# Softmax sums gathered into one 128x128 tile, inverted there, and spread back by picking products

## The diff under test

The sums of one pair are 2 heads x 512 queries, 1024 numbers. `total` now gathers them in a 128x128 tile: four column groups of 32 partitions, each the product of a half matrix of ones (16 columns of ones and 16 of zeros, then the other way round) with 128 queries of one head, two products added per group. VectorE inverts that 128x128 tile in one instruction into `over_sum`. A new step, `spread_sums`, makes four products of 128x128 with `sum_row`, whose columns pick one row for each head; they put the inverted sums on all partitions of bank 3, and `normalise` reads them there, from PSUM instead of SBUF. In the loop, `spread_sums(p - 1)` stands behind `weigh(p, 1)` on TensorE, and `normalise(p - 1)` now stands ahead of the last `max_tile` on VectorE. `max_rows` and the last `total` wait for `norm` instead of `recip`. `sum_row` is loaded once with the plain weights.

```diff
-                    for hh, r in enumerate(heads):
-                        ins = mm(ps[r, 3, :], ones[:], acc[p % 2][:, T * hh:T * hh + T])
+                    for half in range(2):
+                        for g in range(4):
+                            at = T * (g // 2) + P * (2 * (g % 2) + half)
+                            ins = mm(ps[32 * g:32 * g + 32, 3, 0:P], half_ones[:, half], acc[p % 2][:, at:at + P],
+                                     start=half == 0, stop=half == 1)
                     ins.then_inc(s["sum"], 1)
+
+                def spread_sums(p):
+                    pe.wait_ge(plain_in, PLAIN_IN)
+                    pe.wait_ge(s["recip"], past(s["recip"]) + p + 1)
+                    for q in range(TT):
+                        ins = mm(ps[:, 3, tok[q]], sum_row[:, q], over_sum[:])
+                    ins.then_inc(s["rsum"], 1)
...
                     weigh(p, 1)
+                    if p >= 1:
+                        spread_sums(p - 1)
                     score(p, 3)
...
                 if begin_next:
-                    beside()
+                    beside(range(2))
+                spread_sums(last)
+                if begin_next:
+                    beside(range(2, 2 * TT))
                 project_chunk(NC - 1).then_inc(s["proj"], 1)
...
-                def reciprocal(p, half):
...
-                    c = slice(T // 2 * half, T // 2 * half + T // 2)
-                    v.reciprocal(over_sum[:, c], ps[:, 3, c]).then_inc(s["recip"], 1)
+                def reciprocal(p):
...
+                    v.reciprocal(over_sum[:], ps[:, 3, 0:P]).then_inc(s["recip"], 1)
...
-                    v.tensor_tensor(ZT[p], ZT[p], over_sum[:], ALU.mult).then_inc(s["norm"], 1)
+                    v.tensor_tensor(ZT[p], ZT[p], ps[:, 3, :], ALU.mult).then_inc(s["norm"], 1)
```

More of the change, by code:

```diff
@@ L42 @@
     "mt_A": PAIRS - 1, "mrow_A": PAIRS - 1, "score_A": TT * PAIRS, "prob_A": TT * PAIRS, "padd_A": (TT - 1) * PAIRS,
-    "pv_A": TT * PAIRS, "z_A": PAIRS, "sum_A": PAIRS, "recip_A": 2 * PAIRS, "norm_A": PAIRS, "proj_A": 1,
+    "pv_A": TT * PAIRS, "z_A": PAIRS, "sum_A": PAIRS, "recip_A": PAIRS, "rsum_A": PAIRS, "norm_A": PAIRS, "proj_A": 1,
     "v_mm_E": 10, "v_act_E": 5, "v_dve_E": 5, "ctx_mm_E": 1, "ctx_hi_E": 1, "ctx_lo_E": 1,
@@ L47 @@
     "score_E": SLOTS * PAIRS, "prob_E": SLOTS * PAIRS, "padd_E": (SLOTS - 1) * PAIRS, "pv_E": SLOTS * PAIRS,
-    "z_E": PAIRS, "sum_E": PAIRS, "recip_E": 2 * PAIRS, "norm_E": PAIRS, "proj_E": 1,
+    "z_E": PAIRS, "sum_E": PAIRS, "recip_E": PAIRS, "rsum_E": PAIRS, "norm_E": PAIRS, "proj_E": 1,
     "v_mm_next_A": 2 * TT, "v_act_next_A": 2 * TT, "qk_mm_next_A": 4, "qk_hi_next_A": 4, "qk_lo_next_A": 4,
@@ L94, in build @@
                     ("downF", [P, EXP + 1, 2, P]), ("rC", [P, EXP]), ("rF", [P, EXP]))}
-        ones, lift = sb("ones", [P, DH]), sb("lift", [P, P], F32R)
+        half_ones, sum_row, lift = sb("half_ones", [P, 2, 32]), sb("sum_row", [P, TT, P]), sb("lift", [P, P], F32R)
         bqB, bkB, bD, lnE = sb("bqB", [P, 1]), sb("bkB", [P, 1]), sb("bD", [P, 3]), sb("lnE", [P, 4])
@@ L107, in build @@
         minus_max, ctx_max = sb("minus_max", [P, TT, 2, DH]), sb("ctx_max", [P, 2, TT])
-        over_sum = sb("over_sum", [P, T])
+        over_sum = sb("over_sum", [P, P])
         lg, biased, top, idxf, oh1, oh2, tmp, comb = (sb(n, [P, TT, EXP]) for n in
@@ L191, in build @@
         next_x, x_split, x_split_hi = sig("next_x_loaded"), sig("next_x_split"), sig("next_x_hi")
-        PAIR = "qk_mm qk_hi qk_lo max negmax mt mrow score prob padd pv z sum recip norm proj"
+        PAIR = "qk_mm qk_hi qk_lo max negmax mt mrow score prob padd pv z sum recip rsum norm proj"
         att = {"A": sigs("A", PAIR), "E": sigs("E", PAIR + " v_mm v_act v_dve ctx_mm ctx_hi ctx_lo cmax cneg negall resid")}
@@ L208, in build @@
         first_loads += [(plain_w[n][:], a[n]) for n in small]
-        plain_loads = [(t[:], a[n]) for n, t in plain_w.items() if n not in small] + [(spread[:], a["spread"]), (att_wo[:], a["woA"])]
+        plain_loads = [(t[:], a[n]) for n, t in plain_w.items() if n not in small] + [(spread[:], a["spread"]), (sum_row[:], a["sum_row"]), (att_wo[:], a["woA"])]
         def batch_inputs(one):
@@ L274, in _ @@
             nc.vector.memset(negm[:], 0.0).then_inc(const_ok, 1)
-            nc.vector.memset(ones[:], 1.0).then_inc(const_ok, 1)
+            for half in range(2):
+                nc.vector.memset(half_ones[:, half, 16 * half:16 * half + 16], 1.0).then_inc(const_ok, 1)
+                nc.vector.memset(half_ones[:, half, 16 - 16 * half:32 - 16 * half], 0.0).then_inc(const_ok, 1)
             nc.vector.memset(minus_max[:], 0.0).then_inc(const_ok, 1)
@@ L281, in _ @@
                                                op0=ALU.mult, op1=ALU.subtract).then_inc(w_lo, 1)
-            dve.wait_ge(const_ok, 8)
+            dve.wait_ge(const_ok, 11)
             for hh in range(2):
@@ L638, in max_rows @@
                     if p >= 2:
-                        pe.wait_ge(s["recip"], past(s["recip"]) + 2 * (p - 1))
+                        pe.wait_ge(s["norm"], past(s["norm"]) + p - 1)
                     for q in range(TT):
@@ L679, in total @@
                     if p == PAIRS - 1:
-                        pe.wait_ge(s["recip"], past(s["recip"]) + 2 * p)
-                    for hh, r in enumerate(heads):
-                        ins = mm(ps[r, 3, :], ones[:], acc[p % 2][:, T * hh:T * hh + T])
-                    ins.then_inc(s["sum"], 1)
+                        pe.wait_ge(s["norm"], past(s["norm"]) + p)
+                        pe.wait_ge(plain_in, PLAIN_IN)
+                    for half in range(2):
+                        for g in range(4):
+                            at = T * (g // 2) + P * (2 * (g % 2) + half)
+                            ins = mm(ps[32 * g:32 * g + 32, 3, 0:P], half_ones[:, half], acc[p % 2][:, at:at + P],
+                                     start=half == 0, stop=half == 1)
+                    ins.then_inc(s["sum"], 1)
+                def spread_sums(p):
+                    pe.wait_ge(plain_in, PLAIN_IN)
+                    pe.wait_ge(s["recip"], past(s["recip"]) + p + 1)
+                    for q in range(TT):
+                        ins = mm(ps[:, 3, tok[q]], sum_row[:, q], over_sum[:])
+                    ins.then_inc(s["rsum"], 1)
                 def project_chunk(c):
@@ L767, in attention @@
                         pe.wait_ge(h["negmax"], past(h["negmax"]) + TT)
-                        pe.wait_ge(s["recip"], past(s["recip"]) + 2 * (PAIRS - 1))
+                        pe.wait_ge(s["norm"], past(s["norm"]) + PAIRS - 1)
                         head_rows(h, 3)
@@ L777, in attention, with next_values @@
                 if begin_next:
-                    beside()
+                    beside(range(2))
+                spread_sums(last)
+                if begin_next:
+                    beside(range(2, 2 * TT))
                 project_chunk(NC - 1).then_inc(s["proj"], 1)
-            def next_values():
+            def next_values(groups):
                 h = next_head
@@ L784, in next_values @@
                 pe.wait_ge(att["E"]["prob"], past(att["E"]["prob"]) + (TT + 1) * PAIRS)
-                for g in range(2 * TT):
+                for g in groups:
                     one_value(h, TT, g, (0, 1, 6, 7), split=False)
@@ L1289, in max_tile @@
                     v.tensor_reduce(minus_max[:, q, :, 0], ps[:, 6:8, :], AX, ALU.max, negate=True).then_inc(s["negmax"], 1)
-                def reciprocal(p, half):
[L1292 to L1295, removed]
-                    c = slice(T // 2 * half, T // 2 * half + T // 2)
-                    v.reciprocal(over_sum[:, c], ps[:, 3, c]).then_inc(s["recip"], 1)
+                def reciprocal(p):
+                    dve.wait_ge(s["sum"], past(s["sum"]) + p + 1)
+                    if p >= 1:
+                        dve.wait_ge(s["rsum"], past(s["rsum"]) + p)
+                    v.reciprocal(over_sum[:], ps[:, 3, 0:P]).then_inc(s["recip"], 1)
                 def normalise(p):
-                    dve.wait_ge(s["recip"], past(s["recip"]) + 2 * p + 2)
+                    dve.wait_ge(s["rsum"], past(s["rsum"]) + p + 1)
                     dve.wait_ge(s["z"], past(s["z"]) + p + 1)
-                    v.tensor_tensor(ZT[p], ZT[p], over_sum[:], ALU.mult).then_inc(s["norm"], 1)
+                    v.tensor_tensor(ZT[p], ZT[p], ps[:, 3, :], ALU.mult).then_inc(s["norm"], 1)
                 for p in range(PAIRS):
@@ L1314, in attention @@
                     if p >= 1 and nk == TT:
-                        reciprocal(p - 1, 0)
+                        reciprocal(p - 1)
                     elif nk == TT:
@@ L1326, in attention @@
                         head_max(h, 1)
-                    if p >= 1:
-                        reciprocal(p - 1, 0 if nk > TT else 1)
+                    if p >= 1 and nk > TT:
+                        reciprocal(p - 1)
                     if ahead:
```

(15 more changed lines are left out.)

## The computation

```python
# stage A: w_q, w_k, w_v are (16, 128, 64); x is (4, 512, 128)
scores  = einsum('bhqk,bhmk->bhqm', q, k) * scale
weights = softmax(scores, axis=-1)
z       = einsum('bhqm,bhmk->bhqk', weights, v)
out     = x + z.transpose(0, 2, 1, 3).reshape(b, s, 16 * 64) @ w_o
# stage E: the same over the 512 + 77 keys of cat(norm(ctx), norm(x)), queries from norm(x)
```

## Where the time went without the edit

| | |
|---|---|
| median of three runs | 1875.04 us |
| profiled execution, its own time | 1872.28 us |
| its span | 1871.0 us |
| TensorE matmul busy | 1647.6 us, 88% |
| VectorE busy | 1373.4 us, 73% |
| GpSimd busy | 832.8 us, 45% |
| ScalarE busy | 809.2 us, 43% |
| chain that ended last, by engine | TensorE 69%, VectorE 17%, ScalarE 5% |
| granted TensorE clock, mean | 0.943 |

### Profiler output for the unedited kernel

One profiled execution on the slowest core, in us unless ns is written; L12 is line 12 of the kernel. 1 busy time (PEld: TensorE's weight loads), 2 busy tenths in 40 slices (PEclk: granted clock), 3 DMA queues, 4 the chain that ended last, 5 costly groups with the idle time before them and its releaser, 6 DMA issues.

```text
span 1871.0 us, 24131 instructions
## 1 busy us (share of the span) xinstructions
PE 1647.6 (88%) x9156; PEld 980.6 (52%) x9156; DVE 1373.4 (73%) x2243; ACT 809.2 (43%) x1363; POOL 832.8 (45%) x526
## 2 busy tenths in 40 slices
PE   2998878999997787899998878899999887879988
PEld 1446636545446545544545644654554564465455
DVE  4795686786886688688696679668779667867844
ACT  3442373544542264344452437344445245624421
POOL 0554352664654244266455324246645442516630
PEclk9999957999999899899999989899999998989999
DMA  9000230010001210001000220000100022000000
GB/s 347 1 1 1 81 66 13 1 66 15 1 1 49 64 35 1 19 1 68 12 1 1 80 45 23 19 1 1 68 12 1 1 80 56 12 6 1 1 1 6
DMA packets 32354, 58.92 MB, mean 31 GB/s; under 512 B 20284, under 2 KB 25968, under 8 KB 29680
## 3 DMA queue, kind: packets, MB, share of 16 engines
q1 hardware_dynamic: 32240, 57.39, 9.4%
HBM read 45.84 MB, written 11.53 MB: 31 GB/s over the span
## 4 chain that ended last, share of the span: by engine, by line
PE 69%; DVE 17%; ACT 5%; issue 3%; POOL 2%; DMA 1%; SPq 1%; DVEq 0%; ACTq 0%; POOLq 0%
PE ps L527 66%; ACT arena L1141 2%; DVE negm L1507 2%; PE ps L641 2%; PE ps L830 1%; DVE x L1412 1%; DVE arena L1456 1%; POOL rstd L428 1%; DVE arena L1380 1%; DMA arena_r<-k_scratch 1%; DVE over_sum L1297 1%; DVE stats L1182 1%; ACT arena L1055 1%; DVE arena L1446 1%; DVE minus_max L1289 1%
## 5 line engine op out<-in xcount | busy, mean ns | idle before, releaser
L450 POOL TENSOR_TENSOR arena<-arena 128x1024 f32<-128x1024 f32 x224 | 543.6, 2427 | 415.0 <-ACT arena L1055 397.0
L527 PE MATMUL ps<-arena_r 64*128 64x512 f32 (+3 forms) x2744 | 554.3, 435 | 40.6 <-DMA arena_r<-k_scratch 26.6
L1055 ACT ACTIVATE arena<-ps 128x1024 f32<-128x1024 f32 (+1 forms) x288 | 294.9, 1024 | 371.9 <-PE ps L527 371.9
L527 PEld LDWEIGHTS ps<-arena_r 64*128 64x128 f32 (+2 forms) x2744 | 261.3, 188 | 332.4 <-issue 141.1
L1289 DVE TENSOR_REDUCE minus_max<-ps 128x2 f32<-128x1024 f32 x224 | 269.4, 1203 | 111.9 <-PE ps L527 111.8
L527 PE MATMUL ps<-arena 128*64 128x512 f32 (+1 forms) x1152 | 298.9, 616 | 0.0
L1297 DVE RECIPROCAL over_sum<-ps 128x256 f32<-128x256 f32 x128 | 221.7, 1740 | 89.5 <-PE ps L527 89.5
L1141 ACT ACTIVATE arena<-ps,negm 128x512 f32<-128x512 f32 x256 | 174.3, 703 | 100.1 <-DVE negm L1507 100.0
L1507 DVE TENSOR_REDUCE negm<-ps 128x1 f32<-128x512 f32 x256 | 166.2, 679 | 52.1 <-PE ps L527 52.0
L497 POOL TENSOR_TENSOR arena<-arena,ident 128x512 f32<-128x512 f32 x64 | 81.4, 1271 | 207.4 <-ACT arena L1141 150.1
L428 POOL TENSOR_TENSOR rstd<-veps,neg_half 128x2 f32<-128x2 f32 (+1 forms) x52 | 35.3, 694 | 236.4 <-DVE veps L1191 236.4
(11 more groups left out here) (221 smaller groups left out, 2303.6 us busy)
## 6 DMA issues: line engine op xcount, KB each, us to landing
att_w<-w_scratch SPq DMA_DIRECT2D x7, 3072.0 KB, 10.4
arena_r<-q_scratch SPq DMA_DIRECT2D x16, 256.0 KB
arena_r<-k_scratch SPq DMA_DIRECT2D x32, 128.0 KB
w_scratch<-arena_r SPq DMA_DIRECT2D x1, 3072.0 KB, 11.3
w_scratch<-att_w SPq DMA_DIRECT2D x1, 3072.0 KB, 21.0
att_wo<-woA_dram SPq DMA_DIRECT2D x4, 512.0 KB, 3.3
att_wo<-woE_dram SPq DMA_DIRECT2D x4, 512.0 KB, 11.8
q_scratch<-arena SPq DMA_DIRECT2D x8, 192.0 KB, 2.8
```

The costliest lines, as they stand in the source:

```text
L450: nc.gpsimd.tensor_tensor(acc[p % 2][0:r], first[0:r], pt[(nk * p + k) % SLOTS][0:r], ALU.add).then_inc(s["padd"], 1)
L527: return pe.matmul(out, lhsT, rhs, start=start, stop=stop, skip_group_check=True)
L1055: nc.scalar.activation(pt[i % SLOTS][0:n].rearrange("p (hh t) -> p hh t", hh=2), ps[0:n, 0:2, :], ACT.Exp).then_inc(s["prob"], 1)
```

## On the chip

Change in run time: +1.3%.

The kernel after takes 1897.49 us, the median of four runs (1895.18 to 1901.59), against 1874.83 us before (four runs). The ratio is 1.0129, with a 95% interval from 1.0114 to 1.0144: slower by 1.3%, or 22.7 us. The profiled executions differ by as much: spans of 1893.9 and 1871.0 us, 22.9 us apart.

What follows compares the result with a forecast made beforehand. TensorE was taken to set the pace, with VectorE's work mostly off the path. 27 us more for 59 pairs, less 8.5 at stage ends and 4.5 in stages A, made 14 us more: 1889 us, between 1870 and 1904.

Steps and rivals of the forecast that it cites:

- a sum of 14 us: Whole kernel: 27 us more for 59 pairs, less 8.5 at stage ends, less 4.5 of TensorE idle time in stages A.
- TensorE paces the loops and VectorE's relief is off the path: Stage A: TensorE busy 99.61 of 103.00 us, VectorE 84.05; of some 155 us less VectorE busy time, little is waited for.
- 4.5 us for such waits in the four stages A: Stages A: a third of TensorE's 3.39 us idle time in each may vanish with the VectorE load, 4.5 us over four.
- the size of the net TensorE cost of a pair: 56 loop pairs and 3 in front of a next batch: 0.45 us more each, 27 us for 59.
- 0.94 us for the spread: Between two scores on TensorE: eight added 128-column instructions take 0.94 us, from 48 of them taking 5.62 us.
- 0.39 for the shorter sum: The sum on TensorE: sixteen short instructions take 0.64 us where four took 1.03, so 0.39 us less a pair.
- 0.1 hidden: Slot before the next score, which ScalarE releases just as the weighing ends: perhaps 0.1 us of the spread is hidden.
- The five stage ends with no work of a next batch beside them: TensorE idles 3.11 us there; shorter reciprocal and sum, less the spread, give about 1.7 us each, 8.5 in all.
- The way to the other side that was named: Slot before the score hides 0.6 us: loops gain nothing or lose 3, ends give 13, about 1864 us; faster had 0.15.

## Looking back

### Why the prediction was right, and where its sizes were off

The forecast was slower, 1889 us within 1870 to 1904, by a sum of 14 us; measured were 22.7 us more, 1897.49 us.

**The main cause: the spread lies on TensorE's path with its full length.** In each pair eight more TensorE instructions stand between a weighing and the next score, and they hold that score back by 1.08 us (from 1.01 to 2.09 us between the two), where the shorter sum saves 0.28. The 56 pair steps of the loops (a step runs from one pair's sums to the next pair's) grew by 40.3 us in all. With one of the four spread products left, and every wait and place as in the changed kernel, the delay became 0.42 us, a typical pair step fell from 13.12 to 12.44 us in stage A and from 15.58 to 14.91 in stage E, and the ratio to the kernel before from 1.0129 to 0.9932.

**That TensorE paces the loops and VectorE's relief is off the path was right.** With the kernel before changed in nothing but its reciprocals, from 256 to 64 columns each, VectorE lost 153 us of reciprocals, and the 56 pair steps became 3.1 us shorter (776.8 to 773.7), 0.10 us each in stage A and nothing in stage E. The forecast had 4.5 us for such waits in the four stages A.

**The step that failed is the size of the net TensorE cost of a pair**: 0.94 us for the spread, less 0.39 for the shorter sum, less 0.1 hidden, 0.45 us. It is 1.08 less 0.28, 0.80 us. In stage E a typical pair step grew by 0.78; in stage A, where the relief of VectorE takes 0.10 off again, by 0.71. Three parts were off:

- The spread costs 1.08 us and not 0.94. The 0.94 was the steady rate of a long row of such products. Each instruction does take about 0.11 us, but the first ones bring some 0.2 us with them, as the kernel with one spread product shows (0.42 us for two instructions).
- Nothing of it was hidden. Before the change ScalarE's exponential ended just as the weighing did, so the score followed at once (exponential done at 508.49 us, score from 508.60 in the trace before); a spread between them only delays the score.
- The shorter sum saves 0.28 to 0.30 us and not 0.39. Its own step in TensorE's timeline did fall by 0.39 us, from 0.96 (515.30 to 516.26) to 0.57 (509.55 to 510.12), but it starts 1.87 us behind the weighing of two key tiles where the old one started after 1.77. In the kernel before with the shorter sum alone, a pair step of stage E fell by 0.28 to 0.30 us, one of stage A by 0.17 on average. That stage A gets the full 0.28 in the changed kernel was not measured by itself; it is what its 0.71 us leave (1.08 less 0.28 less 0.10 is 0.70).

Together the loops cost 40.3 us more and the three ends with a next batch's work beside them 0.64 us each (from 10.25 to 10.89 us between weighing and next score), 1.9 us: 42.2 us where the forecast, its 4.5 us of vanished waits taken off, had 22.5.

**The five stage ends with no work of a next batch beside them** gave 1.41 us each (6.99 to 5.58 us), 7.1 in all; the forecast had 1.7 and 8.5, where its own terms give 1.9 (3.37 less 0.9, plus 0.39, less 0.94). With the measured sizes they give 1.6 (3.37 less 0.96, plus 0.28, less 1.08), and the added hand-over from the reciprocal to the spread took another 0.15 us (577.98 to 578.13).

**What the forecast lacked is the clock.** Outside the pair steps the trace became 17.4 us shorter (1094.2 to 1076.8). The ends make 7.1 less 1.9 us of that; the other 12.3 us lie in stretches whose code did not change, and were in no term. The mean granted clock rose from 0.943 to 0.953. Before, TensorE idled 3.1 us at those five ends, waiting for the last normalise, and three of them were followed by a stretch at 1.2 GHz (granted clock 0.64, 0.80 and 0.79 over the next 8 us, with 0.50 or 0.51 in the lowest 2 us of each); after, the wait is 0.78 us, and all five go on at full clock. The other kernels fit: with the shorter sum alone, where the wait is 3.13 us, four of five ends go on at a granted clock of 0.79; with one spread product or with the shorter reciprocals alone, where it is 0.78 and 0.71 us, all ten go on at full clock.

That idle time alone can do this: the kernel before, with idle products filling it and nothing else changed, took 1860.48 us, 0.9931 of its time (0.9905 to 0.9957), with the same pair steps, the same ends, and 11.5 us less outside the pair steps. The page "TensorE: Matmul & The Clock Gate" of the Trainium skill, under "What's actually happening", says that the clock of the array is set by how busy it has been recently; the traces here agree, 1.2 GHz behind three of five ends with an idle wait of 3.1 us and behind none of the five where the wait was filled. Not shown is that the whole 12.3 us of the changed kernel come from its ends, or the whole 11.5 us of the filled waits: by an estimate from their granted clocks, the 8 us behind the three slow ends lost some 6 us (8 times 0.36, 0.20 and 0.21), and the dips elsewhere move between the traces. No kernel with the change and a lengthened wait was run.

So two misses stood against each other: the loops cost 19.7 us more than forecast, the stretches whose code did not change gave 12.3 us that were not forecast, the ends 1.4 less. 14 + 19.7 - 12.3 + 1.4 = 22.8 us. That the time fell inside the range is in part luck: without these 12.3 us it would have been about 1910 us, above the 1904 that the range allowed.

**The way to the other side that was named**, a slot that hides 0.6 us of the spread behind ScalarE, did not happen: the score waited the full 1.08 us. The 13 us that it gave the ends had the 4.5 us of loop waits in them.

### What to carry to other kernels

Work taken from an engine that waits is worth what the waits for it show, and work given in exchange to the engine that paces the loop costs all it takes: here 2.4 us of VectorE's reciprocal a pair, taken away alone, bought 0.06 us in the loop, and the 1.08 us of TensorE given in exchange were paid in full. Size a short group of products by the delay of the next instruction behind such a group, not by the steady rate of a long row. And look at what follows an idle wait of the engine with the clock: in this kernel, filling five waits of 3 us with idle products gave 0.7% with pair steps and ends as long as before.

### What the runs showed of the hardware that had not been expected

- The reciprocal's time goes with its columns: 1740 ns for 256, 953 for 128, 545 for 64, between 6.1 and 6.4 ns for each further column, where a product of 512 columns takes 676 ns at its shortest.
- The normalise of 512 columns took 1821 ns on average before (676 to 2920), 687 with the inverted sums in PSUM, but also 860 with them still in SBUF and only the reciprocals shortened. So with two SBUF inputs it matters where it falls: of the long ones in the trace before, the one at 511.30 (2.91 us) began 0.03 us into a GpSimd addition that ended at 513.66, and ended 0.55 us behind it; with the reciprocals shortened, the one at 505.22 began 0.06 us ahead of such an addition and took 681 ns. With the inverted sums in PSUM all 56 of the loops began within a GpSimd addition, and each took 686 to 692 ns. The page "SBUF — State Buffer" of the Trainium skill, under "SBUF: two separate sides", says that a VectorE operation with two SBUF inputs and a GpSimd operation that reads SBUF take turns at a port that they share; these durations agree with it.
- The sixteen instructions of the gather, each on one of four groups of 32 columns, took 0.57 us from their start to the next instruction, about 36 ns each, against 0.11 us for each instruction of the 128-column spread.
